# Row statistics of the output stage: paired sums held in PSUM, short VectorE operations without two SBUF operands

**Profile.** How to read it: one execution, slowest core, us unless ns; L and a number is a source line. 1 busy time by engine, 2 the same in 40 slices (tenths; PEclk the granted TensorE clock), 3 DMA queues, 4 the chain that set the end, 5 groups by cost and what they waited for, 6 DMA issues and landing times. The chain is left out here.

```text
span 1928.6 us, 28796 instructions
## 1 busy us (share of the span) xinstructions
PE 1403.4 (73%) x6751; PEld 1006.4 (52%) x6751; DVE 1327.5 (69%) x5372; ACT 906.9 (47%) x2483; POOL 1117.3 (58%) x1197
## 2 busy tenths in 40 slices
PE   0676677666776446650999999995999985778772
PEld 0443454444444345550555555553998873556652
DVE  6466667676765677741899999998772004998994
ACT  2454555555454234430333333333545541877774
POOL 3776566656664777776644444421777774555461
PEclk9877666777676555555999999997999996988896
DMA  4655555655554135531323232221666643887882
GB/s 121 198 163 191 163 185 184 187 166 157 180 170 145 63 117 181 168 134 44 113 94 98 98 97 97 97 84 59 209 210 188 191 135 129 287 275 262 273 279 95
DMA packets 164717, 303.16 MB, mean 157 GB/s; under 512 B 26202, under 2 KB 80982, under 8 KB 164634
## 3 DMA queue, kind: packets, MB, share of 16 engines
q1 hardware_dynamic: 118690, 194.44, 31.2%
q0 software_dynamic: 31456, 56.62, 10.9%
q10 hardware_dynamic: 14488, 51.22, 6.7%
HBM read 168.75 MB, written 141.29 MB: 161 GB/s over the span
## 5 line engine op out<-in xcount | busy, mean ns | idle before, releaser
L633 POOL DMA_INDIRECT gathered_f<-in_x,gather_idx x392 | 375.6, 958 | 244.5 <-issue 113.0
L1400 PE MATMUL ps_p_m<-bases_sb_m,gathered_t_m 128*128 128x512 f32 x784 | 358.0, 600 | 0.0
L1354 POOL DMA_INDIRECT gathered_m<-x_table,gather_idx x196 | 188.3, 961 | 195.4 <-PE ps_t_m L1381 138.1
L1666 POOL DMA_INDIRECT delta_table<-delta_s,scatter_idx x197 | 194.3, 986 | 124.0 <-ACT delta_s L1622 70.4
L642 POOL DMA_INDIRECT x_table<-rows,scatter_idx x197 | 205.2, 1042 | 65.9 <-issue 62.4
L1975 POOL TENSOR_TENSOR rows<-rows,a_all_o 128x256 f32<-128x256 f32 x196 | 150.7, 800 | 156.7 <-DMA rows<-delta_table 132.6
L1471 DVE SCALAR_TENSOR_TENSOR even_m<-ps_p_m,coef_g_m,even_m 128x128 f32<-128x128 f32 x588 | 201.7, 343 | 35.9 <-ACT odd_m L1438 35.8
L1400 PEld LDWEIGHTS ps_p_m<-bases_sb_m,gathered_t_m 128*128 128x128 f32 x784 | 142.2, 191 | 141.9 <-issue 141.2
L1471 DVE SCALAR_TENSOR_TENSOR odd_m<-ps_p_m,coef_g_m,odd_m 128x128 f32<-128x128 f32 x588 | 200.0, 340 | 0.0
L723 PE MATMUL ps_t_f<-ident,gathered_f 128*128 128x128 f32 x392 | 83.7, 363 | 151.9 <-DMA gathered_f<-in_x,gather_idx 111.2
L1437 ACT ACTIVATE even_m<-ps_p_m,coef_g_m 128x128 f32<-128x128 f32 x196 | 72.1, 368 | 220.8 <-PE ps_p_m L1400 218.3
(11 more groups left out here) (343 smaller groups left out, 3074.1 us busy)
## 6 DMA issues: line engine op xcount, KB each, us to landing
xin_f<-in_x SPq DMA_DIRECT2D x48, 512.0 KB, 4.8
x_table<-xin_f ACTq DMA_DIRECT2D x48, 512.0 KB, 3.1
delta_table<-zeros_m SPq DMA_DIRECT2D x48, 512.0 KB
xg_s<-x_table SPq DMA_DIRECT2D x48, 512.0 KB
rows<-x_table SPq DMA_DIRECT2D x48, 512.0 KB, 5.2
rows<-delta_table SPq DMA_DIRECT2D x48, 512.0 KB, 6.9
out<-rows ACTq DMA_DIRECT2D x48, 512.0 KB, 6.5
xd_kept<-gathered_f SPq DMA_DIRECT2D x49, 256.0 KB
```

Source lines behind the costliest of these rows:

```text
L633: nc.gpsimd.indirect_dma_start(out=ends[:, s, e, j, :], out_offset=None, in_=m["x"][:, :], in_offset=bass.IndirectOffsetOnAxis(ap=gather_i ...
L1354: nc.gpsimd.indirect_dma_start(out=ends[:, s4, j, :], out_offset=None, in_=m["x1_table"][:, :], in_offset=bass.IndirectOffsetOnAxis(ap=gat ...
L1400: last = mm(ps_p[:, j % 2, half, :, :], s_t, bases_sb[:, half * 512:(half + 1) * 512], start=True, stop=True)
L1666: nc.gpsimd.indirect_dma_start(out=m["delta_table"][:, :], out_offset=bass.IndirectOffsetOnAxis(ap=m["scatter_idx"][:, col + j:col + j + 1 ...
```

**Starting point.**

- time, median of 3 (lowest to highest): 1933.43 us (1932.26 to 1934.36)
- the profiled execution: its own time, its span: 1930.3 us, 1928.6 us
- VectorE busy over the span: 1327.5 us (69%)
- TensorE, ScalarE, GpSimd busy over the span: 1403.4, 906.9, 1117.3 us
- VectorE busy from 1800 to 1900 us: 90.08 us of 100
- ScalarE, TensorE matmul, GpSimd busy there: 75.17, 77.51, 48.83 us
- granted TensorE clock there: 0.86 of full speed
- DMA share, bytes moved there: 0.73 of the 16 engines, 246 GB/s

**Task.**

```python
def _layernorm(x, axis=-1, eps=1e-05):
    m = jnp.mean(x, axis=axis, keepdims=True)
    v = jnp.var(x, axis=axis, keepdims=True)
    return (x - m) / jnp.sqrt(v + eps)
...
    x = _layernorm(x + _L0_gnn_ref(x, src, dst, edge_weight, ...), axis=-1)
    x = _layernorm(x + _L1_gnn_ref(x, deg_isqrt[:, None], src, dst, edge_type_32, ...), axis=-1)
```

```python
        ft = accum * norm
        ft = ft + w_bias + x @ w_loop
        mu = jnp.mean(ft, axis=0)
        var = jnp.mean((ft - mu) ** 2, axis=0)
        ft = bn_gamma * (ft - mu) / jnp.sqrt(var + EPS) + bn_beta
        return jax.nn.relu(ft)
```

**Change tried.** The five short operations that combine the `bn_stats` results are replaced. `tensor_reduce` makes the two sums over even and odd halves in one operation, the difference of the means is formed as the sum minus twice the second mean, in two copies (one to SBUF, one to PSUM), and the square and the final sum each read one SBUF and one PSUM tile. The combined sums lie in PSUM (`ps_m`, one bank) instead of SBUF (`mv`). The final sum comes behind the second relu operation instead of ahead of it, and the reciprocal behind all eight `bn_stats` instead of between the fourth and the fifth. `shift` reads its sum from PSUM, directly behind the reciprocal.

```diff
@@ -1752,6 +1752,31 @@
                 .then_inc(s_var, 1)
 
 
+def output_stats_steps(nc, st, part, diff, var, x, n):
+
+    tt, stt = nc.vector.tensor_tensor, nc.vector.scalar_tensor_tensor
+    halves = st.rearrange("p n (h k) -> p n k h", h=2)
+
+    def rows(a, b):
+        for j in range(a, b):
+            last = nc.vector.bn_stats(st[:, j, :], x[:, j, :])
+        return last
+
+    def sums():
+        return nc.vector.tensor_reduce(part[:, 0:2, :].rearrange("p k n -> p n k"), halves[:, :, 1:3, :], AX.X, ALU.add)
+
+    def differences():
+        stt(diff, st[:, :, 4], -2.0, part[:, 0, :], ALU.mult, ALU.add)
+        return stt(part[:, 2, :], st[:, :, 4], -2.0, part[:, 0, :], ALU.mult, ALU.add)
+
+    def square():
+        return stt(diff, diff, D / 4.0, part[:, 2, :], ALU.mult, ALU.mult)
+
+    def finish():
+        return tt(var, diff, part[:, 1, :], ALU.add)
+    return rows, sums, differences, square, finish
+
+
 def output(nc, m):
 
     rows, ident = m["rows"], m["ident"]
@@ -1782,19 +1807,22 @@
         w_scaled = sb("w_scaled", [D, D])
         x1_t = sb("x1_t", [P, 2, CH * P])
         st = sb("st", [P, 4, CH, 6])
-        mv = sb("mv", [P, 4, 3, CH])
+        diff = sb("diff", [P, 4, CH])
+        var = sb("var", [P, 4, CH])
         sd = sb("sd", [P, 4, CH])
         rstd = sb("rstd", [P, 4, CH])
         shift = sb("shift", [P, 4, CH])
         ps_t = ps("ps_t", [P, 2, G * P])
         ps_u = ps("ps_u", [P, 2, CH, D])
         ps_a = ps("ps_a", [P, 512])
+        ps_m = ps("ps_m", [P, 512])
+        mv = ps_m[:, 0:4 * CH * 3].rearrange("p (s k j) -> p s k j", s=4, k=3)
         turned, turned_sb, lin = (sems(n) for n in ("turned", "turned_sb", "lin"))
         x_in, x_used, d_in, d_scaled, zed, sd_ready, scale_ready, normed, x_out = (
             sems(n, 4) for n in ("x_in", "x_used", "d_in", "d_scaled", "zed", "sd_ready", "scale_ready",
                                  "normed", "x_out"))
-        s_add, s_relu, s_stat, s_rows, s_sqrt, s_sqrt_done, s_a, s_bc, s_ready, s_tail = (
-            sems(n, 1)[0] for n in ("add", "relu", "stat", "rows", "sqrt", "sqrt_done", "a", "bc", "ready", "tail"))
+        s_add, s_relu, s_stat, s_rstd, s_rows, s_sqrt, s_sqrt_done, s_a, s_bc, s_ready, s_tail = (
+            sems(n, 1)[0] for n in ("add", "relu", "stat", "rstd", "rows", "sqrt", "sqrt_done", "a", "bc", "ready", "tail"))
         block = c.enter_context(nc.Block())
         STATS = 4
 
@@ -1859,7 +1887,7 @@
             def deviation(t):
                 s4, u4 = t.slot(4), t.uses(4)
                 act.wait_ge(zed[s4], u4 + 1)
-                nc.scalar.activation(sd[:, s4, :], mv[:, s4, 1, :], ACT.Sqrt, bias=m["eps_col"][:, :],
+                nc.scalar.activation(sd[:, s4, :], var[:, s4, :], ACT.Sqrt, bias=m["eps_col"][:, :],
                                      scale=1.0 / D).then_inc(sd_ready[s4], 1)
 
             def normalise(t, j0, j1):
@@ -1912,6 +1940,11 @@
             link(nc.vector.tensor_copy(a_all[:, :], ps_a[:, 0:D]))
             tt(w_scaled[:, :], m["wloop_sb"][:, :], a_all[:, :], ALU.mult).then_inc(s_ready, 1)
 
+            def steps_of(t):
+                s4 = t.slot(4)
+                return output_stats_steps(nc, st[:, s4, :, :], mv[:, s4, :, :], diff[:, s4, :], var[:, s4, :],
+                                          z[:, s4, :, :], CH)
+
             def step(t, p):
 
                 halves = [slice(h * G, (h + 1) * G) for h in range(2)]
@@ -1920,7 +1953,7 @@
                     stat = LoopChain(dve, s_stat, STATS, p.g)
                     stat.n = 1
                     stat.wait(1)
-                    parts, finish = row_stats_steps(nc, st[:, q4, :, :], mv[:, q4, :, :], P, z[:, q4, :, :], CH)
+                    _, sums, differences, square, finish = steps_of(p)
                 if t:
                     s, u, s4, u4 = t.slot(), t.uses(), t.slot(4), t.uses(4)
                     add = LoopChain(dve, s_add, 2, t.g)
@@ -1930,37 +1963,39 @@
                     add(tt(z[:, s4, halves[0], :], ps_u[:, s, halves[0], :], delta[:, s4, halves[0], :], ALU.add),
                         wait=False)
                 if p:
-                    stat(parts[1](), wait=not t)
+                    stat(sums(), wait=not t)
                 if t:
                     add(tt(z[:, s4, halves[1], :], ps_u[:, s, halves[1], :], delta[:, s4, halves[1], :], ALU.add),
                         wait=False)
                 if p:
                     stat.wait(2)
-                    stat(parts[2](), wait=not t)
+                    stat(differences(), wait=not t)
                 if t:
                     add.wait(1)
                     stt(z[:, s4, halves[0], :], z[:, s4, halves[0], :], 0.0, x1[:, s4, halves[0], :], ALU.max, ALU.add)\
                         .then_inc(s_relu, 1)
                 if p:
                     stat.wait(3)
-                    finish().then_inc(zed[q4], 1)
+                    stat(square(), wait=not t)
                 if t:
                     add.wait(2)
                     stt(z[:, s4, halves[1], :], z[:, s4, halves[1], :], 0.0, x1[:, s4, halves[1], :], ALU.max, ALU.add)\
                         .then_inc(x_used[s4], 1)
-                    first, _ = row_stats_steps(nc, st[:, s4, :, :], mv[:, s4, :, :], P, z[:, s4, :, :], CH)
+                if p:
+                    stat.wait(4)
+                    finish().then_inc(zed[q4], 1)
+                if t:
+                    measure, *_ = steps_of(t)
                     dve.wait_ge(s_relu, t.g + 1)
-                    first[0](0, G)
+                    measure(0, G)
+                    dve.wait_ge(x_used[s4], u4 + 1)
+                    own = LoopChain(dve, s_stat, STATS, t.g)
+                    own(measure(G, CH), wait=False)
                 if p:
                     dve.wait_ge(sd_ready[q4], p.uses(4) + 1)
-                    stat(nc.vector.reciprocal(rstd[:, q4, :], sd[:, q4, :]), wait=not t)
-                if t:
-                    dve.wait_ge(x_used[s4], u4 + 1)
-                    own = LoopChain(dve, s_stat, STATS, t.g)
-                    own(first[0](G, CH), wait=False)
-                if p:
-                    stat.wait(4)
-                    stt(shift[:, q4, :], mv[:, q4, 2, :], -0.5, rstd[:, q4, :], ALU.mult, ALU.mult)\
+                    nc.vector.reciprocal(rstd[:, q4, :], sd[:, q4, :]).then_inc(s_rstd, 1)
+                    dve.wait_ge(s_rstd, p.g + 1)
+                    stt(shift[:, q4, :], mv[:, q4, 0, :], -0.5, rstd[:, q4, :], ALU.mult, ALU.mult)\
                         .then_inc(scale_ready[q4], 1)
             in_turns(dve, lambda t: step(t, t.prev()), peeled=2)
             step(None, LAST)
```

**Outcome.** Slower: a run takes 0.95% more time than it did.

The changed kernel takes 1950.05 us (median of four runs, 1944.25 to 1972.85) against 1933.89 us of the kernel before (four runs, 1932.26 to 1937.88): ratio 1.0095, 95% interval 1.0053 to 1.0136. It is slower, and its time lies outside the range.

A forecast was written before the change was run, and what follows sets the result against it. VectorE, busy 89.41 us of 100 in the output stage, was taken to end most turns. Its work falls 0.4 us a turn, 19 us over 47 turns; 40% reaches the end, 7.5 us: 1926 us, 8 in 10 between 1912 and 1938.

The forecast's parts named there:

- the range: Whole kernel: 8 in 10 between 1912 and 1938 us, around the predicted 1926 us.
- this waiting: VectorE's short two-SBUF-operand operations in the output stage waiting on GpSimd: about 0.65 us a turn, 30 us over the stage.
- Some waiting should move to the two relu operations: Output stage, VectorE: the relu operations still read two SBUF operands and take over 0.1 us of waiting with GpSimd.
- the forecast 0.4: Output stage: VectorE's work falls by 0.4 us a turn, 19 us over 47 turns.
- the predicted 1926 us: Whole kernel: forecast time after the change, with 7.5 us gained.
- I count 40% as reaching the end: Output stage: of the 19 us less VectorE work, 40% shortens the kernel, as some turns wait for other engines or DMA.
- the 7.5 us that were forecast to be gained: Whole kernel: the 40% of VectorE's 19 us saving that was to reach the end.
- the prediction's strongest case for a longer time: Output stage: relu waits with GpSimd and later variance lengthen the ScalarE and TensorE loop 0.15 us a turn, ending at 1940 us.
- VectorE as the busiest engine there: Output stage: VectorE is busy 89.41 us of 100, so turns of about 6 us end mostly with its chain.
- The rival: Output stage, theory B of the experiments: the relu operations take over the waits with GpSimd's multiplication; no chance given.

**Why the prediction was wrong.**

The main cause of the measured loss is the place of one short operation. The change moved the final sum of the variance from ahead of the second relu operation to behind it. With only that sum put back ahead of the second relu, the changed kernel took 1932.18 us instead of 1950.05; with only that sum put behind it, the kernel before took 1969.88 us instead of 1934.29. Both edits leave the operations and their operands as they are.

The timelines show how late the variance comes: the time from the start of a turn's first add to the end of the final sum, averaged over 48 turns of each profiled execution. Beside it stands the length of a turn, from first add to first add, averaged over the first 46:

| kernel | variance ready after | a turn | time |
|---|---|---|---|
| changed, all steps of the statistics one place forward | 2.33 us | 5.54 us | 1927.51 us |
| changed, final sum ahead of the second relu | 2.50 us | 5.73 us | 1932.18 us |
| before | 2.82 us | 5.67 us | 1933.89 us |
| changed | 3.06 us | 6.11 us | 1950.05 us |
| before, final sum behind the second relu | 3.40 us | 6.57 us | 1969.88 us |
| changed, square root behind all eight normalisations | 3.22 us | 5.34 us | 1916.61 us |

Down to the last line, the later the variance, the longer the time. The turns follow with one exception: with the sum put back they are 0.06 us longer than before the change, though the variance comes 0.32 us sooner. That kernel's 1932.18 us are helped by a start of the stage that came 5.8 us sooner in its profiled execution, in code that no edit touches. So mean lateness alone doesn't set the time. The last line breaks the order because it cuts the path: ScalarE takes its work in order, and in the five kernels above it stands at the square root with four normalisations (1.55 us), the issue of the output and the copy of the transposed rows behind it. TensorE waits for that copy, and VectorE for TensorE's product. With the four normalisations and the issue ahead of the square root, the copy began 0.91 us after the start of the final sum instead of 2.76 us, and the time fell by 33.4 us, although the variance came no sooner than in the changed kernel.

Point by point:

- "One that runs while GpSimd multiplies `delta` lasts 0.71 us", and "I expect most of this waiting to go": right. Summed over the stage, and without the reciprocal and the reduction (0.18 us each without GpSimd's work), the small operations spent 30 us above 0.16 us each before the change and 0.6 us after it. The Trainium skill, "SBUF — State Buffer", section "Who interferes with whom", states: "A DVE instruction with two SBUF inputs contends with a GpSimd instruction that reads SBUF". By that rule the small operations on one SBUF and one PSUM tile are free of it, and the trace agrees: 154 ns for the final sum against 314.
- "Some waiting should move to the two relu operations, which still read two SBUF operands: 0.1 us": right in kind. They averaged 771 and 795 ns after 725 and 690, 0.15 us a turn; with the steps moved forward 839 and 963 ns, 0.39 us a turn. VectorE's busy time fell by 0.36 us a turn, close to the forecast 0.4. With the steps moved forward the sum of both effects is still a gain: 1927.51 us, 0.35% under the kernel before. That this lies close to the predicted 1926 us is not a confirmation, as it is another order of the steps.
- "the variance comes later in the turn too, which holds ScalarE's queue and so the next transposed rows. I count 40% as reaching the end": this is the step that failed. The prediction saw the path, but booked the delay as a discount on the gain. It was a cost of its own and the larger term: 17.9 us, or 0.37 us a turn over 49 turns, against the 7.5 us that were forecast to be gained. (By the turns of the profiled executions it is 17.4 us over 46, or 0.38 us each.) Even the prediction's strongest case for a longer time had priced it, together with the relu waits, at 0.15 us a turn and 1940 us. Of the fall in VectorE's work nothing reached the end.
- VectorE as the busiest engine there, "so a turn ends mostly with its chain": too short. In the kernel before, ScalarE already waited 33.8 us for the variance and VectorE 29.6 us ahead of its first add. The prediction read all of the 29.6 us as waiting for TensorE's product, in a quarter of the turns; the trace names TensorE for 13.8 us, in 6 turns. These waits are marks of a loop over three engines that in some turns is longer than VectorE's own work. After the change they were 53.2 and 60.8 us, 57.5 us of it in 27 turns for TensorE's product.

TensorE's clock goes with it. From 1620 to 1900 us the granted clock was 0.87 before, 0.82 after, 0.77 with the old operations and the late sum, 0.84 with the sum alone put back, 0.87 with the steps moved forward and 0.88 with the square root last. In one long turn of the changed kernel, from 1651.4 us, TensorE was idle for 3.1 us before its transposes; eight of them then took 1.97 us, the pace of 1.2 GHz, where they take 1.15 us at 2.4 GHz, and a half's products 2.0 us instead of 1.16. So a longer wait also makes TensorE's part of the loop longer. TensorE's busy time for the same matmuls of 46 turns rose from 4.46 to 4.79 us a turn, and to 5.10 us with the old operations and the late sum. How much of the 17.9 us is the delay itself and how much the clock was not separated. The Trainium skill, "TensorE: Matmul & The Clock Gate", section "HAM oscillation — how this bites in real kernels", tells of the same pattern, a wait between bursts after which the next burst starts cold, that is at the lower clock; the trace of the changed kernel agrees, with the two paces just named.

The rival, that the relu operations took over the waits with GpSimd and that this alone cost the time, fell twice: with the steps moved forward those waits were longest and the kernel was faster than before, and without GpSimd's multiplication in either kernel the changed one was still 11.2 us slower (1912.01 against 1900.81; 8.9 us over the 46 turns). But with the multiplication the loss over these turns is 20.1 us. Both relu operations lie ahead of the late sum, so their waits may add to its delay; what share of the loss they have is not shown.

**What to carry to other kernels.**

When a change reorders small operations to relieve a busy engine, follow each result that another in-order engine waits for, and count everything queued behind that wait; a small operation moved behind a long one can cost more than all the waiting it was meant to save. If an engine is 90% busy and two others wait for each other through it, price the loop from add to add beside the busy time. The cheapest cure may lie in the other engine's queue: in the changed kernel the order of ScalarE's work was worth more (33.4 us) than the place of the sum (17.9 us). What that order gives in the kernel before was not measured.

**What the runs showed of the hardware.**

- An operation of VectorE with two SBUF operands and GpSimd's multiplication exclude each other, whatever their size: an 8-element one grew from 0.16 to 0.71 us, a 512-element one from 0.68 to 1.14 us, and GpSimd's four operations from 2.8 to 3.67 us. In the kernel before, the 16 final sums that met the multiplication took 0.62 us on average, the other 33 took 0.155 us. `bn_stats`, and adds with one operand in PSUM, kept 0.27 and 0.69 us beside it.
- For 8 elements it made little difference whether an operand lay in PSUM or in SBUF. Without GpSimd's work `shift`, the same operation in both kernels, took 147 ns with its sum in SBUF and 166 ns with it in PSUM; the final sum, an operation of another kind in each, took 157 and 154 ns. A `tensor_reduce` of 32 values into 16 took 0.18 us.
- Relieving the small operations didn't remove all of the exclusion: the two relu operations together took 0.15 us a turn longer than before in the changed kernel, and 0.39 us with the steps moved forward.
